# Head, routing stage, expert gathers and tail of an attention-and-experts layer: four gather buffers, loads by chunks, logits a tile at a time

### What is the reference?

```python
x = layernorm(x + attention(x, w_qkv, w_o))      # softmax attention, 16 heads, 4 batches of 1024
scores = sigmoid(x @ router_w.T)                 # 32 logits for each token
sc = scores + e_bias
# the best 3 of 8 groups by the sum of their two best scores, then the best 4 experts in them
topk_w = 2.5 * scores[topk] / sum(scores[topk])
# each expert takes its first C = 160 tokens (slots_token, slots_w)
Y = (silu(x[slots] @ W_gate) * (x[slots] @ W_up)) @ W_down
out = zeros.at[slots_token].add(Y * slots_w)
shared = (silu(x @ shared_gate.T) * (x @ shared_up.T)) @ shared_down.T
return layernorm(x + out + shared)
```

### Which lines change?

- Head: a piece of x is one chunk of 128 of the 512 rows by 512 tokens, where it was all four chunks by 128 tokens. The weights of Q are loaded ahead of x, those of V behind it, and the first head's projections go Q, K for the first half of the tokens, then Q, K for the second, then V. Each product of a chunk waits for that chunk alone.
- Routing: the logits of a turn are taken tile by tile, each after a quarter of the products of a `gate_up`, or between the parts of the first `down`. All of `gate_up(0, 0)` goes between the last head's tiles. `down` takes three chunks of tiles 0 to 2, then their last chunk, then all of tile 3.
- The inverse roots of turns 6 and 7 of the first normalization (`scale_x`) go from VectorE to GpSimd.
- Loads: the store of turn 7 is issued behind the load of turn 5, and the late load of turn 5 ahead of the waits that the output loads stand behind.
- Experts: four gather buffers in place of two, so that a gather is issued six experts ahead in place of four.
- Tail: `stats_o(0)` moves behind two subtractions, and turn 5 has one scaling in place of two, its first two tiles written by VectorE.

The diff, without the lines that only rename a buffer's index, a group's number or a new semaphore:

```diff
--- before.py
+++ after.py
@@ -206,11 +206,11 @@
     ones_f = rows_c[:, 0, 0:P]
-    first_x = [x_raw]
+    first_x = [x_raw.rearrange("p c t -> p (c t)")]
     for buf in (ex, val):
-        first_x += [buf[:, a, b * NB:b * NB + NB].rearrange("p (c t) -> p c t", c=C)
-                    for a in range(2) for b in range(HALVES)]
-    W_AFTER = (0, T // 2 - 1, T - 3)
+        first_x += [buf[:, a, b * NB:b * NB + NB] for a in range(2) for b in range(HALVES)]
+    FIRST_ORDER = ((0, 0), (1, 0), (0, 1), (1, 1), (2, 0), (2, 1))
+    first_place = [(k % C, slice(k // C * NB, k // C * NB + NB)) for k in range(T)]
@@ -249,7 +249,11 @@
     rows_buf = [rows_a, rows_b[:], rows_c[:]]
-    xg = rows_a_own[0:HALF].rearrange("p (q h d) -> p q h d", q=2, h=2)
+    xg_two = rows_a_own[0:HALF].rearrange("p (q h d) -> p q h d", q=2, h=2)
+    xg_more = rounded(qk[0:HALF, 0].rearrange("p r a s -> p (r a s)"))[:, 0:4 * (D + E)]\
+        .rearrange("p (q h d) -> p q h d", q=2, h=2)
+    xg = [xg_two[:, 0], xg_two[:, 1], xg_more[:, 0], xg_more[:, 1]]
+    AHEAD = len(xg)
...
@@ -413,6 +418,12 @@
         return finished(i, 0) if s == 1 else finished(i - 1, 1) if isinstance(i, int) else None
+    def group(m, g):
+        return FIRST_ORDER[g] if isinstance(m, int) and m == 0 else divmod(g, 2)
+    SHARED_IN_HEAD = (range(0, 8), range(8, 16), range(16, 20), range(20, 24))
@@ -516,14 +527,19 @@
             i = OUT_ORDER.index(c)
-            on_sp.wait_ge(act_o, TT * i + tiles[-1] + 1)
+            if c == 5 and tiles[0] == 0:
+                on_sp.wait_ge(dve_z, 2)
+            else:
+                on_sp.wait_ge(act_o, TT * i + tiles[-1] + 1 - (2 if c == 5 else 0))
...
-        for k in range(T):
-            sp.dma_start(first_x[k], xT_dram[:, k]).then_inc(in_first[k], 16)
-            if k in W_AFTER:
-                load_w(0, 0, [W_AFTER.index(k)])
+        load_w(0, 0, [Q])
+        for k, (c, at) in enumerate(first_place):
+            sp.dma_start(first_x[k], xT_first[:, c, at]).then_inc(in_first[k], 16)
+            if k == C - 1:
+                load_w(0, 0, [K])
+        load_w(0, 0, [V])
@@ -560,9 +576,9 @@
         load_rows(4)
-        store_x(7)
...
         load_rows(5)
+        store_x(7)
@@ -577,6 +593,7 @@
         load_late(3)
+        load_late(5)
@@ -584,7 +601,6 @@
         load_o(0)
-        load_late(5)
@@ -655,12 +671,12 @@
         def gather(e):
-            on_pool.wait_ge(pe_et, 2 * (e - 1))
-            on_pool.wait_ge(act_wt, e - 1)
+            on_pool.wait_ge(pe_et, 2 * (e - AHEAD + 1))
+            on_pool.wait_ge(act_wt, e - AHEAD + 1)
             for h in range(2):
-                pool.indirect_dma_start(xg[:, e % 2, h], None, x2_wide,
+                pool.indirect_dma_start(xg[e % AHEAD][:, h], None, x2_wide,
                                         bass.IndirectOffsetOnAxis(who[:, h, e:e + 1], 0),
-                                        bounds_check=N - 1, oob_is_err=False).then_inc(in_ex[e % 2][h], 16)
+                                        bounds_check=N - 1, oob_is_err=False).then_inc(in_ex[e % AHEAD][h], 16)
@@ -697,6 +713,7 @@
                                ALU.subtract).then_inc(pool_s, 1)
+        scale_x(6)
@@ -707,6 +724,8 @@
             pool.dma_start(rows_of(weights_of, c), dense[:, c % 2]).then_inc(out_w[c % 2], 16)
+            if c == 1:
+                scale_x(7)
@@ -714,13 +733,16 @@
         pool.wait_ge(dve_who, 1)
-        for e in range(4):
+        gather(0)
+        gather(1)
+        pool.wait_ge(pe_d, TT * len(EARLY))
+        for e in range(2, 6):
...
         for e in range(E):
-            if e + 4 < E:
-                gather(e + 4)
+            if e + 6 < E:
+                gather(e + 6)
...
@@ -829,7 +851,7 @@
             i = OUT_ORDER.index(c)
-            on_act.wait_ge(dve_o, i + 1 + (c == 5 and tiles[0] == 2))
+            on_act.wait_ge(dve_o, i + 1)
@@ -837,7 +859,7 @@
             on_act.wait_ge(in_w[r], 16 * (m + 1))
-            on_act.wait_ge(pe_g, G * (m - 1) + 2 * r + 2)
+            on_act.wait_ge(pe_g, G * (m - 1) + (3 if isinstance(m, int) and (m, r) == (1, Q) else 2 * r + 2))
...
@@ -920,19 +942,22 @@
-        for k in range(T):
+        hi_w(0, Q)
+        for k, (c, at) in enumerate(first_place):
+            if k == C:
+                hi_w(0, K)
+            if k == C + 2:
+                hi_g(0, 0, 0)
             on_act.wait_ge(in_first[k], 16)
-            act.copy(xt[:, 0, HI, :, k * P:k * P + P], first_x[k]).then_inc(act_x, 1)
-            if k in W_AFTER:
-                hi_w(0, W_AFTER.index(k))
-        for g in range(2):
-            hi_g(0, 0, g)
+            act.copy(xt[:, 0, HI, c, at], first_x[k]).then_inc(act_x, 1)
+        hi_g(0, 0, 1)
+        hi_w(0, V)
+        hi_g(0, 0, 2)
         hi_w(1, Q)
-        for g in range(2, 4):
-            hi_g(0, 0, g)
+        hi_g(0, 0, 3)
         hi_w(1, K)
-        for g in range(4, 6):
-            hi_g(0, 0, g)
+        hi_g(0, 0, 4)
+        hi_g(0, 0, 5)
@@ -1051,7 +1076,6 @@
         write_o(3)
-        write_o(5, range(0, 2))
@@ -1060,12 +1084,6 @@
         link = Chain(dve, ln_c)
-        def scale_x(c):
-            on_dve.wait_ge(act_q, 2 * TT * (c + 1))
-            on_dve.wait_ge(act_ln, TT * (c - 1))
-            ln_rsqrt(dve, link, EPS, n_square[:, c % 2], small[:, 0], n_scale[:, c % 2], small[:, 2], 1.0 / D)
-            tt(n_shift[:, c % 2], n_mean[:, c % 2], n_scale[:, c % 2], ALU.mult).then_inc(scaled, 1)
@@ -1078,6 +1096,13 @@
             link.settle()
+        def write_last(c, tiles):
+            q, i = OUT_BUF[c], OUT_ORDER.index(c)
+            on_dve.wait_ge(dve_o, i + 1)
+            for j in tiles:
+                ts(out_rows[q][:, j], out_rows[q][:, j], o_scale[:, i, j:j + 1], o_shift[:, i, j:j + 1],
+                   ALU.mult, ALU.add).then_inc(dve_z, 1)
...
@@ -1321,12 +1346,13 @@
         dve.tensor_copy(ones[:], ones_f).then_inc(dve_1, 1)
-        for k in range(T):
-            at = slice(k * P, k * P + P)
+        for k, (c, at) in enumerate(first_place):
+            if k == C + 2:
+                lo_g(0, 0, 0)
             on_dve.wait_ge(act_x, k + 1)
-            dve.tensor_tensor(xt[:, 0, LO, :, at], first_x[k], rounded(xt[:, 0, HI, :, at]),
+            dve.tensor_tensor(xt[:, 0, LO, c, at], first_x[k], rounded(xt[:, 0, HI, c, at]),
                               ALU.subtract).then_inc(pool_x, 1)
-        for g in range(4):
+        for g in range(1, 4):
@@ -1361,7 +1387,6 @@
         lo_t(2, 3)
-        scale_x(6)
@@ -1400,8 +1425,6 @@
             collect(u)
-            if u == 2:
-                scale_x(7)
@@ -1459,10 +1482,10 @@
         share_step(5, 0)
-        stats_o(0)
...
         lo_t(3, 1, True)
+        stats_o(0)
@@ -1499,12 +1522,12 @@
         add_shared(5, 1)
-        stats_o(5, range(0, 2))
-        scale_o(5, 1, range(0, 2))
         add_shared(5, 2)
+        stats_o(5, range(0, 3))
         add_shared(5, 3)
-        stats_o(5, range(2, 4))
-        scale_o(5, 1, range(2, 4))
+        stats_o(5, range(3, 4))
+        scale_o(5)
+        write_last(5, range(0, 2))
@@ -1542,8 +1565,10 @@
-        def logits(c):
-            if c == 0:
+        def logits(c, tiles=range(TT)):
+            if tiles[0] > 0:
+                pass
+            elif c == 0:
@@ -1552,21 +1577,27 @@
             if split(c, False):
-                on_pe.wait_ge(dve_t, TT * (share(c) + 1))
+                on_pe.wait_ge(dve_t, TT * share(c) + tiles[-1] + 1)
                 x = parts[:, PARTS_OF[c]]
-                for j in range(TT):
+                for j in tiles:
...
             else:
-                on_pe.wait_ge(act_t, TT * (c + 1))
-                for j in range(TT):
+                on_pe.wait_ge(act_t, TT * t_index(c, False) + tiles[-1] + 1)
+                for j in tiles:
...
                                         start=(k == 0), stop=(k == KC - 1))
-            ins.then_inc(pe_r, 1)
+            if tiles[-1] == TT - 1:
+                ins.then_inc(pe_r, 1)
+        def gate_up_and_logits(n, f, c):
+            for j in range(TT):
+                gate_up(n, f, range(6 * j, 6 * j + 6))
+                logits(c, [j])
@@ -1626,24 +1657,31 @@
                 on_pe.wait_ge(pool_s, 2)
+            down_start(n, range(TT - 1))
+            down_end(n, range(TT - 1))
+            down_part(TT - 1, range(IC))
+        def down_start(n, tiles):
             on_pe.wait_ge(dve_h, IC * (n + 1) - 1)
-            for j in range(TT):
+            for j in tiles:
...
                 down_part(j, range(IC - 1))
+        def down_end(n, tiles):
             on_pe.wait_ge(dve_h, IC * (n + 1))
-            for j in range(TT):
+            for j in tiles:
...
@@ -1676,12 +1714,14 @@
-            r, half = divmod(g, 2)
+            r, half = group(m, g)
...
             for c in range(C):
+                if isinstance(m, int) and m == 0:
+                    on_pe.wait_ge(pool_x, C * half + c + 1)
@@ -1749,12 +1789,10 @@
```

(45 more changed lines are left out.)

### What does the profiler show before the change?

One profiled execution on the slowest core, in us unless ns is written; L12 is line 12 of the kernel. 1 busy time (PEld: TensorE's weight loads), 2 busy tenths in 40 slices (PEclk: granted clock), 3 DMA queues, 4 the chain that ended last, 5 costly groups with the idle time before them and its releaser, 6 DMA issues.

```text
span 2811.3 us, 41829 instructions
## 1 busy us (share of the span) xinstructions
PE 2752.7 (98%) x13088; PEld 2284.4 (81%) x13088; DVE 2186.4 (78%) x3204; ACT 1407.5 (50%) x2497; POOL 637.5 (23%) x627
## 2 busy tenths in 40 slices
PE   8999999999999999999999999999999999999987
PEld 6888888888888888888888888888887788888876
DVE  5888888888888888888888888888888777433346
ACT  4555555566555555755555556555555331344424
POOL 2212121122122222221111213212111100366510
PEclk9999999999999999999999999999999989999999
DMA  3111111113111111221111113111110411478843
GB/s 117 38 35 35 36 34 37 34 34 113 37 34 37 34 34 38 64 85 35 34 34 34 35 36 108 34 37 34 37 38 27 138 49 40 159 225 233 247 134 135
DMA packets 212712, 193.53 MB, mean 69 GB/s; under 512 B 14620, under 2 KB 166172, under 8 KB 212624
## 3 DMA queue, kind: packets, MB, share of 16 engines
q1 hardware_dynamic: 202128, 180.47, 20.4%
q0 software_dynamic: 10496, 12.02, 2.1%
HBM read 166.41 MB, written 36.18 MB: 72 GB/s over the span
## 4 chain that ended last, share of the span: by engine, by line
PE 91%; DVE 4%; issue 2%; DMA 1%; ACT 1%; SPq 0%; POOL 0%; ACTq 0%; DVEq 0%; POOLq 0%
PE banks L1686 36%; PE banks L1701 24%; PE banks L1724 12%; PE banks L1659 5%; PE banks L1611 4%; PE banks L1672 3%; PE banks L1620 3%; PE banks L1711 2%; PE banks L1646 1%; PE banks L1542 1%; DVE colsum L1249 1%; DVE neg_max L1234 0%; PE banks L1567 0%; DMA rows_a<-x_wide 0%; DVE xt L1094 0%
## 5 line engine op out<-in xcount | busy, mean ns | idle before, releaser
L1686 PE MATMUL banks<-xt,w_sb 128*128 (+1 forms) x4608 | 1108.0, 389 | 10.4 <-DVE xt L1327 10.4
L1686 PEld LDWEIGHTS banks<-xt,w_sb 128*128 128x128 f32 x4608 | 866.1, 188 | 190.6 <-DVE xt L1327 10.9
L887 ACT ACTIVATE rows_a<-banks,neg_max 128x1024 f32<-128x1024 f32 x512 | 572.0, 1117 | 892.8 <-DVE neg_max L1234 892.4
L1234 DVE TENSOR_REDUCE neg_max<-banks 128x1 f32<-128x1024 f32 x512 | 625.8, 1222 | 285.5 <-PE banks L1701 282.5
L1701 PE MATMUL banks<-qk 128*128 128x512 f32 x3072 | 779.8, 389 | 4.6 <-ACT rows_a L887 4.6
L1701 PEld LDWEIGHTS banks<-qk 128*128 128x128 f32 x3072 | 576.1, 188 | 126.0 <-issue 3.4
L1249 DVE SCALAR_TENSOR_TENSOR colsum<-rows_a,inv,colsum 128x1024 f32<-128x1024 f32 x448 | 586.3, 1309 | 18.8 <-DVE inv L1241 1.5
L609 POOL TENSOR_TENSOR w_sb<-raws,w_sb 128x512 fp32r<-128x512 f32 x192 | 257.9, 1343 | 1205.0 <-ACT w_sb L841 1205.0
L1724 PE MATMUL banks<-wo_sb,val 128*128 128x512 f32 x1536 | 372.3, 391 | 1.4 <-DVE y_sb L1284 1.2
L1724 PEld LDWEIGHTS banks<-wo_sb,val 128*128 128x128 f32 x1536 | 285.9, 188 | 68.4 <-DVE y_sb L1284 7.9
L1611 PE MATMUL banks<-xt 128*128 128x512 f32 x768 | 194.2, 413 | 1.2 <-DVE xt L1094 1.2
(11 more groups left out here) (179 smaller groups left out, 2259.5 us busy)
## 6 DMA issues: line engine op xcount, KB each, us to landing
raws<-in_w_qkv SPq DMA_DIRECT2D x192, 256.0 KB, 2.9
wo_raw<-in_w_o SPq DMA_DIRECT2D x64, 256.0 KB, 2.8
y_sb<-in_x SPq DMA_DIRECT2D x32, 256.0 KB, 4.0
raw_own<-in_w_gate SPq DMA_DIRECT2D x16, 512.0 KB
raw_own<-in_w_up SPq DMA_DIRECT2D x16, 512.0 KB
raw_own<-in_w_down SPq DMA_DIRECT2D x16, 512.0 KB
raws<-in_xT SPq DMA_DIRECT2D x25, 256.0 KB, 2.9
x_wide<-y_sb SPq DMA_DIRECT2D x24, 256.0 KB, 3.5
```

What stands on the lines that cost most here:

```text
L887: act.activation(ex[:, t % 2], p_s[:, t % 2], ACT.Exp, bias=neg_max[:, t % 2], accum_out=rowsum[:, t % 2]).then_inc(act_e, 1)
L1234: dve.tensor_reduce(neg_max[:, t % 2], p_s[:, t % 2], AX_X, ALU.max, negate=True)\
L1686: ins = pe.matmul(p_g[:, g % 2], w_sb[:, a, r, c], xt_part(batch_par, b, c, half * NB, NB), start=(c == 0 and (a, b) == PASSES[0]), stop=( ...
```

### How long did it take before?

| what | value |
|---|---|
| three runs, us | 2819.93, 2819.82, 2814.19 (median 2819.82) |
| profiled execution, us | 2812.99 |
| its span, us | 2811.3 |
| mean granted TensorE clock of the span | 0.989 |
| busy share of the span | TensorE 98%, VectorE 78%, ScalarE 50%, GpSimd 23% |
| share of the chain of waits that ended last | TensorE 91%, VectorE 4% |

### What was expected?

TensorE was taken to bound nearly the whole span, leaving its idle time, slow stretches and the two ends to win. Terms of 13, 5.5, 5, 5 and 4.5 us sum to 33: 2819.8 - 33, about 2787 us, likely 2774 to 2803.

### What happened to the run time?

New time over old: 0.9964, so close to no change.

The changed kernel takes 2801.8 us (median of 16 runs, 2799.01 to 2809.94), the kernel before 2814.03 us over as many runs (2805.4 to 2819.93): a ratio of 0.9964, 95% interval 0.9953 to 0.9974. It is faster, by 12 us where 33 were forecast. The profiled execution has a span of 2798.4 us, 12.9 less than before.

What follows compares the result with a forecast made beforehand.

Steps and rivals of the forecast that it cites:

- the routing term: Routing: 13 of 28 us won from low clock (18.6) and idling (9), with small logit products between large ones.
- that step of the term: Routing: the load of turn 5 no longer waits behind a store; no size of its own given.
- The rival named in the prediction: Routing: mixed products hold the clock down, VectorE's later chain adds waits; some 40 us against 20 won, about 2840; chance 0.03.
- Late shared turns: Late shared turns: of 9.7 us waiting for VectorE's subtractions, 5.8 once behind the statistics that move, 5.5 us won.
- Expert gathers: Experts: transposes wait 6.7 us with no releaser shown, most likely on gathers, which four buffers would cover; 5 us won.
- Head: Head: chunks let TensorE start before the last pieces come, some 39 products left behind the last; 5 us taken of about 9.
- Tail: Tail, 10 us long: one scaling in place of two, and statistics under TensorE's last tile, take 4.5 us off.

### Why was the prediction wrong: the routing stage lost time where a gain was counted?

**The direction was right, and the size was nearly three times too large.** The forecast took 33 us off 2819.8, the median of three runs, and named 2787. Over 16 runs the kernel before takes 2814.03 us and the changed kernel 2801.8: 12 us less. That this lies inside the stated 2774 to 2803 is luck: taken off 2819.8, the same 12 us give about 2808.

**The step that failed is the routing term.** The prediction counted 13 us of gain in routing, because TensorE lost time there to a low clock and to idling, and the logits would now stand between large products. In the profile the stage became 11.8 us longer, 211.49 instead of 199.69 us: TensorE's idle time, which the prediction counted with 9 us among what could be won, rose from 11.5 to 27.4 us, and the low clock gave back 4.1 us of busy time. The 18.6 us put on the clock were also taken over the whole stretches, idle time included; over the busy time alone they are 17.5. With TensorE's order in this stage put back and all else changed, the kernel took 2784.65 us. So the new order costs 17 us, and this is the main cause of the measured outcome: the rest of the change is worth 29 us, and the order takes more than half of it away. With the old order the stage took 194.38 us, 5.3 less than before, and the wait of 3.6 us for the load of turn 5 was gone: that step of the term came true.

**How the order costs.** VectorE's chain for a turn (choose groups, choose experts, weigh, place) stands behind the logits of that turn and behind work on the transposes of a later one. TensorE's counts, fills and next products then wait for parts of that chain. The change put parts of the first `down` ahead of both, and in the loop it moved the logits of turns 2, 4 and 6 from ahead of a `gate_up` into it. VectorE waits 29.9 us for logits in place of 4.4, and TensorE's idle time is 27.4 us in place of 11.5. With the first section's order put back the two are 17.0 and 17.8, with the loop's order put back 18.6 and 17.6, with both 7.7 and 8.5. Of TensorE's longest waits, 17.7 us are for VectorE (6.8 before), 5.9 for an operand from GpSimd and 2.4 for ScalarE, because the logits of turn 3 came earlier and not later.

How much of VectorE's waiting reaches TensorE is read from single traces, and it is not one to one. With the old first section, and the logits of the loop late but undivided, VectorE waited 9.8 us more for logits than with the whole order put back. TensorE then waited only 1.8 us more for VectorE and 2.3 more for ScalarE, and the other 5.7 us of a stage 10.0 us longer were busy time at a lower clock. The times of these two runs have overlapping intervals.

**The prediction had seen this and sized it wrongly.** It said that VectorE is busy for 113 of 150 us in dependent steps, gets some logits later, and that part of the idling should stay or return. It took that as a smaller gain, and as a loss only in a rival with a chance of 0.03. A chain that is busy for three quarters of a stage and waits only 4.4 us for logits can have little slack to give; this fits the waits, and no run tests it by itself. The Trainium skill, "PSUM — Partial Sum Buffer", section "Engine vs sequencer instructions", states that VectorE's queue is strictly first in, first out. The trace agrees: the addition that TensorE's `gate_up(1, 0)` waited for ran at 2228.83 us, behind steps of a chain that had begun at 2216.44, though its last products were issued at 2214.78, and TensorE stood 5.35 us for it.

**The first section had two waits of its own.** There the first `down` was put ahead of the first logits, and its second operand came from GpSimd only at 2200.89 us, so TensorE waited 5.9 us; the other wait is that of 5.35 us for the addition. Putting back this section alone ended both and gave 11.6 us (2790.24 us). Moving only the first logits ahead of `down` gave 2798.44 us, not clear of the changed kernel. VectorE then had the logits at 2198.91 us, but stood 13.15 us for the first tiles of turn 2, whose transposes were still behind three parts of `down`, and TensorE's 5.35 us stayed. By these waits the larger cost here is `down` ahead of the transposes, not the place of the logits; how much the operand adds stays open.

**The clock did what was hoped, in small.** Dividing the logits among the products does hold the clock in the traces: in the run with the first section put back, 180.62 us of busy time in routing at a mean granted clock of 0.94, against 191.51 at 0.86 with the same logits whole. But in the change as made TensorE's busy time came down by only 4.1 us, from 188.23 to 184.09. Behind two of its new waits the granted clock was 0.50, the lower of its two levels: nine products took 4.21 us behind the wait of 5.9 and 2.33 further on, six took 2.90 behind that of 5.35 and 1.63 further on.

**The other four terms came out near their sum, 20 us forecast and 24.7 measured, two of them larger and two smaller.** None was put back alone; they are read from one execution of each kernel.

- Late shared turns: 5.5 us forecast, 9.3 measured. The 9.7 us that the prediction set there are a total over the span; TensorE stood 7.05 us in these turns (111.09 - 104.04), 5.8 of them at once. The statistics no longer hold up VectorE's subtractions, the wait of 5.8 us is gone, and so are two of 0.6 and the slow products behind the first: TensorE is busy for all of 101.77 us, at a clock of 1.00 in place of 0.97.
- Expert gathers: 5 us forecast, 7.9 measured. The transposes' waits without a releaser fell from 6.7 to 0.3 us, which fits waits on gathers (the trace before shows TensorE's weight load waiting 4.3 us for one), though no run has the four buffers alone. Busy time also fell, from 250.67 to 248.65.
- Head: 5 us forecast, 3.4 measured at its end: the products behind it begin at 25.38 instead of 28.75 us (4.15 up to the end of the heads). TensorE starts at 6.37 instead of 9.78 us, and from 8.22 us on 69 products run without a gap, so the pieces of x no longer set the pace.
- Tail: 4.5 us forecast, 3.3 measured, from the last product's end to the end of the span. One scaling instead of two, but the last addition and the last statistics still stand in front of it.

**The rival named in the prediction half held.** It had the mixed products keeping the clock low while VectorE's later chain adds waits. The second half happened, at 16 us of added idle time; the first did not: the mean granted clock in routing went from 0.89 to 0.91.

### What carries over to other kernels?

Before moving small products that feed another engine's chain, look at that engine's waits for them: where it waits little and stays busy in dependent steps, its input can be on the critical path even if TensorE is busy nearly all the time. Here 25.5 us more waiting of VectorE came with 15.9 us more idling of TensorE. Look at every input of the chain: with the logits moved back alone, VectorE stood for the transposes behind them. Mixing small products between large ones held the clock, so keep it for those whose result nobody waits for soon, and see that their own inputs are there: one set of logits came 2.4 us too early. And put back each part of a bundled change: 29 us of gain were here hidden behind a loss of 17.

### What did the runs show of the hardware?

Idle time is not the only thing ahead of a slow stretch. With the logits of a turn whole, TensorE ran them with eight transposes and the counts, without a gap, between 2287.03 and 2291.87 us. The granted clock was 1.00 over the logits, 0.84 over the transposes and counts and 0.79 over the 24 products behind, which took 7.10 us instead of 5.75: part of them ran at the lower of the two levels, 1.2 in place of 2.4 GHz. With the same small products divided among four groups of six large ones, the whole of that turn's stretch, 2281.99 to 2333.26 us, had a granted clock of 1.00. The Trainium skill, "TensorE: Matmul & The Clock Gate", section "What's actually happening", states that the engine's recent activity sets which of two levels it is granted; the trace agrees, and shows in these two stretches that small products without any gap can also stand ahead of the lower one.
